# Layer 1 projection: normalisation on VectorE, third parts on GpSimd, variance products in separate row groups, memsets of the attention operands in another order

## The chip, the core and the metric

The kernel runs on one core of a Trainium2 chip, as one launch. Its time is the device time in microseconds; of the kernel before three runs are known. One execution was profiled.

## What is computed

The network has three layers: an attention with 16 heads of 8 channels over 4 x 1024 tokens of 128 channels, a gated delta-rule layer with a scan over tokens, and a mixture of 8 experts with two chosen per token. The kernel applies them with layer normalisations between. Only the first layer's projection is touched by the change:

```
q = split_heads(x @ Wq.T);  k = split_heads(x @ Wk.T);  v = split_heads(x @ Wv.T)
q_c = q - q.mean(-1);       k_c = k - k.mean(-1)
cov = einsum(q_c, k_c) / d
q_var = (q_c * q_c).sum(-1) / (d - 1);   k_var = (k_c * k_c).sum(-1) / (d - 1)
var = q_var k_var / d
attn = softmax(cov + var);  out = (attn @ v) @ Wo.T
```

Here x is the layer-normalised input, d is 8. The scores are one product with 9 rows per head, 8 of q_c and one of q_var.

## The kernel before

The function project_qkv goes over the 4096 tokens in 8 chunks of 512; chunk c is written (i, p) with c = 2 i + p, and p picks one of two buffers. The engines each run their own instruction list in order and meet at semaphores:

- **ScalarE** normalises four tiles of 128 tokens into xn, one chunk ahead (`normalise`, L248); then for its chunk it squares ps_q and ps_k (L285) and copies them to bf16 as first parts (L286), makes the first bf16 part of the variances of the chunk behind (`variance_part1`, L255), the second parts of q and k (L293) and of the variance (`variance_part2`, L259).
- **TensorE** turns xn into ps_x (`turn`, L306), projects q, k (L313) and V (L317), then sums the squares per head with a selector (`variances`, L325): w = 0 and w = 1 accumulate into the same 48 rows of ps_var.
- **VectorE** takes the statistics of the normalisation, makes the weights (`take_qkv_weights`, L411 to L418: centred per head, q scaled), copies ps_x to xnT (`take_turned`, L363), subtracts the first part from q and k (rest, L444) and from the variances (`variance_rest`, L374), takes V in four copies (`take_v`, L368), and makes the third bf16 parts of q, k (L454) and of the variances (`variance_part3`, L379).
- **GpSimd** clears constants and then the unused rows of the attention operands q_op[0..3] and k_op[0..3] (L235), and fills three rows of each k_op with ones (L239). It has nothing else to do in this function.
- **SyncE** issues the stores of the parts to memory (`store`, L473; `store_variances`, L481). Behind the stores of chunk 2 it waits until chunks 0 and 1 are stored and the operands cleared, and then issues the early loads of the first group of heads (`load_terms`, L523 and L527), which all go through the same queue as the stores.

ScalarE may write the parts of chunk c only when chunk c - 2 is stored: `wait_used(act, s_out[p], 32 * i)` stands ahead of L285. The order is the written one; a loop of two rounds carries chunks 2 to 5, chunks 0, 1, 6 and 7 stand outside it. After it a barrier ends the function, and attend starts. There VectorE takes row maxima from PSUM (L797) and GpSimd splits them in bf16 parts (`split_max`, L603 to L607), which go into the three rows of q_op that face the ones.

## Time and profile before

| | us |
|---|---|
| median of 3 runs | 1755.01 |
| lowest and highest run | 1751.46, 1756.98 |
| span of the profiled execution | 1754.1 |
| projection: first instruction to the start of attention | 76.0 |

The span goes from the first to the last instruction of the profiled execution; the page gives no other time for it. The projection is 4.3% of the span. In the rows below a line of the timeline gives start, duration (of all instructions merged into the line, from the first start to the last end), engine, source line, operation, what is written and read, the count, and in brackets the idle time ahead of it and who ended it. Two instructions of one engine overlap somewhat, so the distance of two starts is less than a duration.

### The profile page before, as it was taken

Reading aid. Unit: us, or ns where it says so; the run is one execution under the profiler, and the core shown is the slowest. Engines: PE = TensorE matmul, PEld = TensorE weight load, DVE = VectorE, ACT = ScalarE, POOL = GpSimd, SP = SyncE. Lnnn points to the kernel's source line nnn. Section 1 sums busy time; section 2 is a strip of 40 time slices with the busy share of each in tenths; the row PEclk is TensorE's granted clock in tenths of the full one; section 3 lists DMA queues with packets and bytes.
Section 4 is the critical chain, followed back from the end, with each engine's and each line's share of the span. In section 5 each row is a group of like instructions: output and inputs, shape, how many; then the busy total and the mean of one; then the engine's idle time right before and its main releaser. Section 6 shows DMA issues by size and latency. Waiting matters only on the chain. (4 is left out here: it accounts for less than half of the span.)

```text
span 1754.1 us, 43083 instructions
## 1 busy us (share of the span) xinstructions
PE 1429.0 (81%) x16319; PEld 850.3 (48%) x16328; DVE 1420.8 (81%) x2748; ACT 1021.0 (58%) x2129; POOL 330.0 (19%) x474
## 2 busy tenths in 40 slices
PE   6699999999999999999799958883510039969998
PEld 3235555545455555546479925641100014435997
DVE  7789999889999999973756569799999989986564
ACT  6448888888888888885546657512542210024564
POOL 7000000000000000000522510000000016555045
PEclk9779999999999999999899978897575569989999
DMA  4521111111111110002121237225224110011222
GB/s 125 159 63 34 33 33 33 33 33 33 33 33 33 33 33 3 4 3 73 68 71 13 27 83 180 58 49 155 60 52 119 41 55 0 1 42 43 60 21 25
DMA packets 88287, 90.02 MB, mean 51 GB/s; under 512 B 20592, under 2 KB 71728, under 8 KB 87568
## 3 DMA queue, kind: packets, MB, share of 16 engines
q1 hardware_dynamic: 73696, 77.20, 17.2%
q0 software_dynamic: 9856, 7.81, 3.0%
q8 instruction: 132, 2.16, 0.5%
q10 hardware_dynamic: 4528, 2.23, 0.5%
q14 instruction: 75, 0.61, 0.1%
HBM read 46.42 MB, written 29.77 MB: 43 GB/s over the span
## 5 line engine op out<-in xcount | busy, mean ns | idle before, releaser
L797 DVE TENSOR_REDUCE att_negmax<-att_ps_max 128x1 f32<-128x1024 f32 x512 | 621.1, 1223 | 73.4 <-PE att_ps_max L667 45.3
L785 ACT ACTIVATE att_probs<-att_ps_prob 128x512 f32<-128x512 f32 x1024 | 556.2, 595 | 135.4 <-PE att_ps_prob L682 132.1
L667 PE MATMUL att_ps_max<-av_k_op,av_q_op 81*32 81x512 bf16 x4096 | 410.5, 394 | 11.5 <-PEq L104 7.9
L682 PE MATMUL att_ps_prob<-av_q_op,av_k_op 99*32 99x512 bf16 x4096 | 404.3, 382 | 2.7 <-DMA av_q_op<-att_nm_parts 1.1
L699 PE MATMUL att_ps_acc<-att_probs,att_vq 128*32 128x256 f32 x4096 | 311.8, 379 | 0.0
L1246 PE MATMUL moe_moe_ps_up<-moe_moe_xgT,moe_moe_wbuf 128*128 x1328 | 178.4, 279 | 0.0
L682 PEld LDWEIGHTS att_ps_prob<-av_q_op,av_k_op 99*32 99x32 bf16 x4096 | 108.4, 95 | 141.9 <-ACT att_probs L785 84.5
L667 PEld LDWEIGHTS att_ps_max<-av_k_op,av_q_op 81*32 81x32 bf16 x4096 | 110.0, 97 | 134.4 <-DVE att_negmax L797 28.2
L699 PEld LDWEIGHTS att_ps_acc<-att_probs,att_vq 128*32 128x32 f32 x4096 | 127.2, 111 | 82.3 <-issue 0.5
L1246 PEld LDWEIGHTS moe_moe_ps_up<-moe_moe_xgT,moe_moe_wbuf 128*128 128x128 f32 x1328 | 164.6, 195 | 0.3 <-issue 0.2
L2493 PE MATMUL out_ps_k<-b_slots 128*128 128x512 bf16 x60 | 23.6, 393 | 150.4 <-PEq L104 142.8
L603 POOL CAST att_nm_parts<-att_nm_rows 16x128 bf16<-16x128 f32 x32 | 9.1, 284 | 639.3 <-ACT att_nm_rows L766 639.3
L2478 POOL TENSOR_TENSOR out_qS<-b_q,out_St 128x1024 f32<-128x1024 f32 x31 | 72.9, 2351 | 284.1 <-DVE out_St L2593 284.1
L2345 ACT ACTIVATE b_slots<-solve_state,solve_decay 128x32 f32<-128x32 f32 x128 | 45.0, 351 | 138.5 <-DVE solve_state L2329 138.5
L1323 ACT ACTIVATE moe_moe_gate<-moe_moe_ps_up 128x256 f32<-128x256 f32 x166 | 63.6, 383 | 91.2 <-PE moe_moe_ps_up L1246 91.2
L1516 DVE SCALAR_TENSOR_TENSOR moe_moe_y<-moe_moe_ps_y,moe_moe_xs,moe_moe_y 128x128 f32 x166 | 58.2, 350 | 58.3 <-issue 54.8
L1315 ACT ACTIVATE moe_moe_wbuf<-all_w_all 128x512 f32 x166 | 103.3, 622 | 0.5 <-issue 0.3
L1256 PE MATMUL moe_moe_ps_y<-all_w_all,moe_moe_hT 128*128 x664 | 101.7, 276 | 1.3 <-DVE moe_moe_y L1516 1.3
L1507 DVE TENSOR_TENSOR moe_moe_hT<-moe_moe_gate,moe_moe_ps_up 128x256 f32<-128x256 f32 x166 | 69.8, 421 | 38.5 <-PE moe_moe_ps_y L1256 31.1
L1256 PEld LDWEIGHTS moe_moe_ps_y<-all_w_all,moe_moe_hT 128*128 128x128 f32 x664 | 87.5, 192 | 2.1 <-issue 2.1
L2493 PEld LDWEIGHTS out_ps_k<-b_slots 128*128 128x128 bf16 x64 | 6.6, 103 | 161.3 <-issue 149.1
L2593 DVE TENSOR_TENSOR_SCAN out_St<-b_a,out_ps_k 128x1024 f32<-128x1024 f32 x31 | 70.9, 2287 | 1.1
(341 smaller groups left out, 2059.4 us busy)
## 6 DMA issues: line engine op xcount, KB each, us to landing
av_k_op<-terms_k SPq DMA_DIRECT2D x48, 216.0 KB
av_q_op<-terms_q SPq DMA_DIRECT2D x144, 72.0 KB
solve_dec_and_windows<-b_k_lane SPq DMA_DIRECT2D x16, 256.0 KB, 4.5
solve_dec_and_windows<-solve_Xw SPq DMA_DIRECT2D x16, 256.0 KB, 3.7
terms_q<-qkv_parts_q SPq DMA_DIRECT2D x8, 384.0 KB, 2.7
terms_k<-qkv_parts_k SPq DMA_DIRECT2D x8, 384.0 KB, 3.3
all_w_all<-in_f_w SPq DMA_DIRECT2D x24, 128.0 KB, 2.5
all_x<-in_a_x ACTq DMA_DIRECT2D x4, 512.0 KB, 7.4
```

Source lines behind the costliest of these rows:

```text
L667: mm = pe.matmul(ps_max[c * STRIP:(c + 1) * STRIP, n % 2, k * CH:(k + 1) * CH], q_op[s][0:R_ALL, qt // CT, h, at:at + STRIP], k_op[s][0:R_ ...
L682: mm = pe.matmul(ps_prob[c * STRIP:(c + 1) * STRIP, j % 2, :], k_op[s][0:R_END, h, at:at + STRIP], q_op[s][0:R_END, half, h, :], start=Tru ...
L699: mm = pe.matmul(ps_acc[half][32 * h:32 * h + 32, cols], vq[:, s % 2, kt, VW * h:VW * h + 32], probs[:, (GH * v + h) % PROBS, cols], start ...
L785: act.activation(probs[:, j % PROBS, :], ps_prob[:, j % 2, :], ACT.Exp).then_inc(s_exp, 1)
L797: dve.tensor_reduce(negmax[:, w % 2, a:a + 1], ps_max[:, n % 2, :], AX.X, ALU.max, negate=True).then_inc(s_maxed, 1)
L1246: mm = pe.matmul(ps_up[n % 3][:, i * P:(i + 1) * P], wbuf[:, n % 3, i * P:(i + 1) * P], xgT[:, bass.ds(row, P)], start=True, stop=True)
L1256: mm = pe.matmul(ps_y[n % 2][:, 0:P], hT[:, n % 3, i * P:(i + 1) * P], wall[:, bass.ds(at0 + (2 * F + i * P), P)], start=(i == 0), stop=(i ...
L1315: act.activation(wbuf[:, n % 3, :], wall[:, bass.ds(at0, 2 * F)], ACT.Copy).then_inc(s_wb, 1)
L1323: act.activation(gate[:, n % 3, :], ps_up[n % 3][:, 0:F], ACT.Silu).then_inc(s_silu, 1)
L1507: dve.tensor_tensor(hT[:, n % 3, :], gate[:, n % 3, :], ps_up[n % 3][:, F:2 * F], ALU.mult).then_inc(s_h, 1)
L2478: pool.tensor_tensor(qS[:, e % 2, :], q[:, b * S:(b + 1) * S], St[:, e % 2, :], ALU.mult).then_inc(s_qS, 1)
L2593: dve.tensor_tensor_scan(St[:, e % 2, :], a[:, tok], ps_k[e % 2][:, :], 0.0, ALU.mult, ALU.add).then_inc(s_S, 1)
```

## The change

- The four normalise instructions of each chunk move from ScalarE (activation with bias and scale) to VectorE (tensor_scalar, multiply and add). They now stand two chunks ahead: after the rests of chunk c those of chunk c + 2 are normalised; (0, 0) and (0, 1) stand around the weights.
- The third parts of q, k and the variances move from VectorE to GpSimd, which waits for the second parts.
- GpSimd clears only the operands of the first group and fills one k_op ahead; the other six clears stand one ahead of the third parts of each chunk 0 to 5. The other three fills stand in attend, ahead of the first `split_max`, and TensorE waits for them before the probabilities of groups 1 to 3.
- The two variance products write 32 and 16 rows of their own, at 64 p and 64 p + 32 of one bank, and no longer accumulate; both waits for squares stand ahead of them. The vparts and vrest buffers of the two p lie in rows 0 to 47 and 64 to 111.
- V is taken in one copy of 512 columns instead of four of 128.

The diff, with a declaration of a semaphore (s_set, in attend) left out:

```diff
@@ -143,12 +143,12 @@
         parts = [m.sb(f"parts_{w}", [P, 2, NPART, CH], BF16) for w in "qk"]
         square = [m.sb(f"square_{w}", [P, 2, CH]) for w in "qk"]
         rest = [m.sb(f"rest_{w}", [P, 2, CH]) for w in "qk"]
-        vparts = m.sb("vparts", [48, 2, NPART, CH], BF16)
-        vrest = m.sb("vrest", [48, 2, CH])
+        vparts = m.sb("vparts", [P, NPART, CH], BF16)
+        vrest = m.sb("vrest", [P, CH])
         ps_x = m.ps("ps_x", [P, CH])
         ps_qk = [[m.ps(f"ps_{w}{p}", [P, CH]) for p in range(2)] for w in "qk"]
         ps_v = m.ps("ps_v", [P, CH])
-        ps_var = [m.ps(f"ps_var{p}", [P, CH]) for p in range(2)]
+        ps_var = m.ps("ps_var", [P, CH])
 
         s_xn = m.sems("xn", 2)
         s_turn = m.sems("turned", 2)
@@ -189,7 +189,11 @@
         s_ln = m.sem("scales")
         block = m.block()
         groups = [slice(0, TB), slice(TB, NT)]
-        turned_qkv, turned_b, turned_o = ps_var[0], ps_x, ps_qk[0][0]
+        turned_qkv, turned_b, turned_o = ps_var, ps_x, ps_qk[0][0]
+
+        def rows_of(p):
+
+            return slice(64 * p, 64 * p + 48)
 
         def ahead(i, p):
 
@@ -229,34 +233,51 @@
 
             pool.memset(g.v1[:, :, :, D:VW], 1.0).then_inc(s_ones, 1)
 
-            n = 1
-            for op in (*g.q_op, *g.k_op):
-                pool.wait_ge(s_ones, n)
-                pool.memset(op[64:P, :, :].bitcast(mybir.dt.uint32), 0).then_inc(s_ones, 1)
-                n += 1
-            for op in g.k_op:
-                pool.wait_ge(s_ones, n)
-                pool.memset(op[R_MAX:R_END, :, :], 1.0).then_inc(s_ones, 1)
-                n += 1
+            ones = Count(pool, s_ones, 1)
+
+            def clear_rows(op):
+                ones.done(pool.memset(op[64:P, :, :].bitcast(mybir.dt.uint32), 0))
+
+            pool.wait_ge(s_ones, 1)
+            clear_rows(g.q_op[0])
+            clear_rows(g.k_op[0])
+            ones.done(pool.memset(g.k_op[0][R_MAX:R_END, :, :], 1.0))
+
+            def third_part(w, i, p):
+                pool.wait_ge(s_p2[w][p], i + 1)
+                pool.tensor_tensor(parts[w][:, p, 2, :], rest[w][:, p, :], parts[w][:, p, 1, :],
+                                   ALU.subtract).then_inc(s_p3[w][p], 1)
+
+            def variance_part3(i, p):
+                at = rows_of(p)
+                pool.wait_ge(s_v2[p], i + 1)
+                pool.tensor_tensor(vparts[at, 2, :], vrest[at, :], vparts[at, 1, :],
+                                   ALU.subtract).then_inc(s_v3[p], 1)
+
+            for c in range(NC_):
+                i, p = divmod(c, 2)
+                if c < 2 * (NQ - 1):
+                    clear_rows((g.q_op, g.k_op)[c % 2][1 + c // 2])
+                for w in range(2):
+                    third_part(w, i, p)
+                pool.wait_ge(s_p3[1][p], i + 1)
+                if c > 0:
+                    variance_part3(*behind(i, p))
+                    pool.wait_ge(s_v3[1 - p], i + p)
+            variance_part3(NC_ // 2 - 1, 1)
 
         @block.scalar
         def _(act):
-            def normalise(i, p):
-                wait_used(act, s_turn[p], i)
-                for t in range(CT):
-                    tile = (2 * i + p) * CT + t
-                    norm = act.activation(xn[:, p, t, :], g.x[:, bass.ds(tile, 1), :], ACT.Identity,
-                                         bias=g.nmr[:, bass.ds(tile, 1)], scale=g.rstd[:, bass.ds(tile, 1)])
-                norm.then_inc(s_xn[p], 1)
-
             def variance_part1(i, p):
+                at = rows_of(p)
                 act.wait_ge(s_var[p], i + 1)
                 wait_used(act, s_vst[p], 32 * i)
-                act.activation(vparts[:, p, 0, :], ps_var[p][0:48, :], ACT.Copy).then_inc(s_v1[p], 1)
+                act.activation(vparts[at, 0, :], ps_var[at, :], ACT.Copy).then_inc(s_v1[p], 1)
 
             def variance_part2(i, p):
+                at = rows_of(p)
                 act.wait_ge(s_vr[p], i + 1)
-                act.activation(vparts[:, p, 1, :], vrest[:, p, :], ACT.Copy).then_inc(s_v2[p], 1)
+                act.activation(vparts[at, 1, :], vrest[at, :], ACT.Copy).then_inc(s_v2[p], 1)
 
             def roots(i):
                 act.wait_ge(s_lnvar, i + 1)
@@ -269,15 +290,9 @@
             act.wait_ge(s_eps, 1)
             act.activation(warm[:, :], eps[:, :], ACT.Sqrt)
             roots(0)
-            act.wait_ge(s_ln, 1)
-            normalise(0, 0)
 
             def body(i, last):
                 for p in range(2):
-                    if is_second(i, p):
-                        act.wait_ge(s_ln, 2)
-                    if not (last and p == 1):
-                        normalise(*ahead(i, p))
                     wait_used(act, s_out[p], 32 * i)
                     for w in range(2):
                         act.wait_ge(s_proj[w][p], i + 1)
@@ -322,8 +337,10 @@
                 wait_used(pe, s_vr[p], i)
                 for w in range(2):
                     pe.wait_ge(s_sq[w][p], i + 1)
-                    mm = pe.matmul(ps_var[p][0:48, :], g.varsel[:, w, :], square[w][:, p, :],
-                                   start=(w == 0), stop=(w == 1))
+                for w in range(2):
+                    at, to = 64 * p + 32 * w, 64 * p + (32, 48)[w]
+                    mm = pe.matmul(ps_var[at:to, :], g.varsel[:, w, 32 * w:(32, 48)[w]], square[w][:, p, :],
+                                   start=True, stop=True)
                 mm.then_inc(s_var[p], 1)
 
             def turn_other_weights():
@@ -362,22 +379,24 @@
                 wait_used(dve, s_v[p], i)
                 dve.tensor_copy(xnT[:, p, :], ps_x[:, :]).then_inc(s_xnT[p], 1)
 
+            def normalise(i, p):
+                for t in range(CT):
+                    tile = (2 * i + p) * CT + t
+                    norm = dve.tensor_scalar(xn[:, p, t, :], g.x[:, bass.ds(tile, 1), :].rearrange("p o c -> p (o c)"),
+                                             g.rstd[:, bass.ds(tile, 1)], g.nmr[:, bass.ds(tile, 1)],
+                                             ALU.mult, ALU.add)
+                norm.then_inc(s_xn[p], 1)
+
             def take_v(i, p):
                 dve.wait_ge(s_v[p], i + 1)
-                for t in range(CT):
-                    took = dve.tensor_copy(g.v1[:, bass.ds((2 * i + p) * CT + t, 1), :, 0:D],
-                                          ps_v[:, t * P:(t + 1) * P].rearrange("p (h d) -> p h d", h=H))
-                took.then_inc(s_vout[p], 1)
+                dve.tensor_copy(g.v1[:, bass.ds((2 * i + p) * CT, CT), :, 0:D],
+                                ps_v[:, :].rearrange("p (t h d) -> p t h d", t=CT, h=H)).then_inc(s_vout[p], 1)
 
             def variance_rest(i, p):
+                at = rows_of(p)
                 dve.wait_ge(s_v1[p], i + 1)
-                dve.tensor_tensor(vrest[:, p, :], ps_var[p][0:48, :], vparts[:, p, 0, :],
+                dve.tensor_tensor(vrest[at, :], ps_var[at, :], vparts[at, 0, :],
                                   ALU.subtract).then_inc(s_vr[p], 1)
-
-            def variance_part3(i, p):
-                dve.wait_ge(s_v2[p], i + 1)
-                dve.tensor_tensor(vparts[:, p, 2, :], vrest[:, p, :], vparts[:, p, 1, :],
-                                  ALU.subtract).then_inc(s_v3[p], 1)
 
             chain = Count(dve, s_chain)
             spread = Count(dve, s_spread)
@@ -427,7 +446,10 @@
             stats(0)
             spreads(0)
             scales(0)
+            dve.wait_ge(s_ln, 1)
+            normalise(0, 0)
             take_qkv_weights()
+            normalise(0, 1)
             take_turned(0, 0)
             for b in range(1, B):
                 stats(b)
@@ -445,19 +467,15 @@
                                           ALU.subtract).then_inc(s_r[w][p], 1)
                     if is_first(i, p):
                         scales(1)
+                        dve.wait_ge(s_ln, 2)
+                    if not last:
+                        normalise(i + 1, p)
                     if not is_first(i, p):
                         variance_rest(*behind(i, p))
                     if not (last and p == 1):
                         take_v(*ahead(i, p))
-                    for w in range(2):
-                        dve.wait_ge(s_p2[w][p], i + 1)
-                        dve.tensor_tensor(parts[w][:, p, 2, :], rest[w][:, p, :], parts[w][:, p, 1, :],
-                                          ALU.subtract).then_inc(s_p3[w][p], 1)
-                    if not is_first(i, p):
-                        variance_part3(*behind(i, p))
             chunk_pairs(dve, body)
             variance_rest(NC_ // 2 - 1, 1)
-            variance_part3(NC_ // 2 - 1, 1)
             take_other_weights()
 
         @block.sync
@@ -479,7 +497,7 @@
                 sp.wait_ge(s_v3[p], i + 1)
                 for w in range(2):
                     sp.dma_start(terms[w][:, D].rearrange("i h t -> h i t"),
-                                 vparts[32 * w:32 * w + H, p, :, :]).then_inc(s_vst[p], 16)
+                                 vparts[64 * p + 32 * w:64 * p + 32 * w + H, :, :]).then_inc(s_vst[p], 16)
 
             for i, n in enumerate(names):
                 sp.dma_start(raw[:, i, :], ins[n]).then_inc(s_wqkv if i < 3 else s_wrest, 16)
@@ -503,7 +521,7 @@
                     for p in range(2):
                         sp.wait_ge(s_out[p], 32)
                         sp.wait_ge(s_vst[p], 32)
-                    sp.wait_ge(s_ones, 1 + 3 * NQ)
+                    sp.wait_ge(s_ones, 4)
                 if c >= 2:
                     for s, i in early[2 * (c - 2):2 * (c - 1)]:
                         load_terms(sp, g, scr, 0, s, i)
@@ -616,6 +635,13 @@
                                  g.v1[:, b * TB:(b + 1) * TB, s * GH:(s + 1) * GH, :].rearrange(
                                      "p t g r -> p t (g r)")).then_inc(s_vq, 1)
                 if u == 0:
+                    for s in range(1, NQ):
+                        if s == 1:
+                            pool.wait_ge(s_vq, 1)
+                        else:
+                            pool.wait_ge(s_set, s - 1)
+                        pool.memset(k_op[s][R_MAX:R_END, :, :], 1.0).then_inc(s_set, 1)
+                    pool.wait_ge(s_set, NQ - 1)
                     split_max(0)
                 split_max(2 * u + 1)
                 if u < B * NQ - 1:
@@ -673,6 +699,8 @@
             def scores_for_prob(b, s, j):
                 u = NQ * b + s
                 half, kt, h = j // STEPS, j % STEPS // GH, j % GH
+                if b == 0 and s > 0 and j == 0:
+                    pe.wait_ge(s_set, s)
                 if j % STEPS == 0:
                     pe.wait_ge(s_nmrow, 16 * NPART * (2 * u + half + 1))
                 if not (b == 0 and s == 0 and j < 2):
```

GpSimd's list from the memset of V's ones on. Before, up to the barrier:

```order
L230 MEMSET av_v 128x512
L235 MEMSET av_q_op 64x2048 x4
L235 MEMSET av_k_op 64x2048 x4
L239 MEMSET av_k_op 3x4096 x4
```

and now, the first eleven rows:

```order
L234 MEMSET av_v 128x512
L239 MEMSET av_q_op 64x2048
L239 MEMSET av_k_op 64x2048
L244 MEMSET av_k_op 3x4096
L239 MEMSET av_q_op 64x2048
L248 TENSOR_TENSOR qkv_parts_q<-qkv_rest_q,qkv_parts_q 128x512
L248 TENSOR_TENSOR qkv_parts_k<-qkv_rest_k,qkv_parts_k 128x512
L239 MEMSET av_k_op 64x2048
L248 TENSOR_TENSOR qkv_parts_q<-qkv_rest_q,qkv_parts_q 128x512
L248 TENSOR_TENSOR qkv_parts_k<-qkv_rest_k,qkv_parts_k 128x512
L254 TENSOR_TENSOR qkv_vparts<-qkv_vrest,qkv_vparts 48x512
```

The fill of 3 x 4096 has moved from the ninth to the third place, a clear stands ahead of the first third part, and 24 subtractions have come in.

VectorE at the start, from the scales on. Before:

```order
L406 SCALAR_TENSOR_TENSOR all_nmr<-qkv_msum,all_rstd 128x8
L411 COPY all_wT<-qkv_ps_var 128x128
L413 TENSOR_REDUCE qkv_headsum<-qkv_ps_var 128x32
L414 TENSOR_SCALAR qkv_headmean<-qkv_headsum 128x32
L415 TENSOR_TENSOR all_wT<-qkv_ps_var,qkv_headmean 128x2x16x8
L418 TENSOR_SCALAR all_wT<-all_wT 128x128
L363 COPY qkv_xnT<-qkv_ps_x 128x512
```

and now:

```order
L425 SCALAR_TENSOR_TENSOR all_nmr<-qkv_msum,all_rstd 128x8
L385 TENSOR_SCALAR qkv_xn<-all_x,all_rstd,all_nmr 128x128 x4
L430 COPY all_wT<-qkv_ps_var 128x128
L432 TENSOR_REDUCE qkv_headsum<-qkv_ps_var 128x32
L433 TENSOR_SCALAR qkv_headmean<-qkv_headsum 128x32
L434 TENSOR_TENSOR all_wT<-qkv_ps_var,qkv_headmean 128x2x16x8
L437 TENSOR_SCALAR all_wT<-all_wT 128x128
L385 TENSOR_SCALAR qkv_xn<-all_x,all_rstd,all_nmr 128x128 x4
L380 COPY qkv_xnT<-qkv_ps_x 128x512
```

Four tensor_scalars stand ahead of the weights and four behind them, ahead of the first xnT.

VectorE in chunk 1, between two copies of ps_x. Before:

```order
L444 TENSOR_TENSOR qkv_rest_q<-qkv_ps_q,qkv_parts_q 128x512
L444 TENSOR_TENSOR qkv_rest_k<-qkv_ps_k,qkv_parts_k 128x512
L374 TENSOR_TENSOR qkv_vrest<-qkv_ps_var,qkv_vparts 48x512
L368 COPY av_v<-qkv_ps_v 128x16x8 x4
L454 TENSOR_TENSOR qkv_parts_q<-qkv_rest_q,qkv_parts_q 128x512
L454 TENSOR_TENSOR qkv_parts_k<-qkv_rest_k,qkv_parts_k 128x512
L379 TENSOR_TENSOR qkv_vparts<-qkv_vrest,qkv_vparts 48x512
```

and now:

```order
L466 TENSOR_TENSOR qkv_rest_q<-qkv_ps_q,qkv_parts_q 128x512
L466 TENSOR_TENSOR qkv_rest_k<-qkv_ps_k,qkv_parts_k 128x512
L385 TENSOR_SCALAR qkv_xn<-all_x,all_rstd,all_nmr 128x128 x4
L398 TENSOR_TENSOR qkv_vrest<-qkv_ps_var,qkv_vparts 48x512
L392 COPY av_v<-qkv_ps_v 128x64x8
```

The four tensor_scalars stand between the rests of q and k and that of the variance; three subtractions and three copies have gone.

## Rows read from the trace of the kernel before

**Rows 1.** The page's first line.

```profile
span 1754.1 us, 43083 instructions
```

**Rows 2.** Timeline of one chunk, TensorE, ScalarE and VectorE.

```profile
30.05 0.66 PE L306 MATMUL qkv_ps_x<-all_ident,qkv_xn 128*128 128x128 f32 x4
...
31.65 1.12 PE L313 MATMUL qkv_ps_q<-qkv_xnT,all_wT 128*128 128x512 f32 x2 [0.94 <-DVE qkv_xnT L363]
...
33.42 0.63 ACT L259 ACTIVATE qkv_vparts<-qkv_vrest 48x512 bf16<-48x512 f32 x1
...
33.95 1.63 ACT L248 ACTIVATE qkv_xn<-all_x,all_nmr,all_rstd 128x128 f32 x4
34.45 1.06 PE L325 MATMUL qkv_ps_var<-qkv_square_q,all_varsel 128*48 128x512 f32 x2
...
35.49 0.57 ACT L285 ACTIVATE qkv_square_q<-qkv_ps_q 128x512 f32<-128x512 f32 x1
...
36.30 0.66 PE L306 MATMUL qkv_ps_x<-all_ident,qkv_xn 128*128 128x128 f32 x4
...
36.72 0.67 DVE L379 TENSOR_TENSOR qkv_vparts<-qkv_vrest,qkv_vparts 48x512 bf16<-48x512 f32 x1
```

**Rows 3.** Timeline of the start, VectorE, GpSimd and TensorE.

```profile
8.28 1.80 POOL L235 MEMSET av_q_op<- 64x2048 uint32 x1
8.30 0.17 DVE L406 SCALAR_TENSOR_TENSOR all_nmr<-qkv_msum,all_rstd 128x8 f32<-128x8 f32 x1
8.39 0.28 DVE L411 COPY all_wT<-qkv_ps_var 128x128 f32<-128x128 f32 x1
...
9.04 1.08 DVE L414 TENSOR_SCALAR qkv_headmean<-qkv_headsum 128x32 f32<-128x32 f32 x1
...
10.79 1.23 DVE L418 TENSOR_SCALAR all_wT<-all_wT 128x128 f32<-128x128 f32 x1
...
12.00 3.66 POOL L235 MEMSET av_q_op<- 64x2048 uint32 x2
...
12.20 2.05 PE L313 MATMUL qkv_ps_q<-qkv_xnT,all_wT 128*128 128x512 f32 x2 [0.87 <-DVE qkv_xnT L363]
```

**Rows 4.** Timeline at 1104 us, GpSimd and VectorE.

```profile
1103.73 1.10 POOL L2111 COPY b_q<-b_k_lane 128x512 f32<-128x512 f32 x1 [80.72 <-POOLq L104]
1104.16 0.73 DVE L2176 TENSOR_SCALAR b_sumsq<-b_sumsq 128x64 f32<-128x64 f32 x1 [1.03 <-ACT b_sumsq L2380]
1104.78 1.10 POOL L2111 COPY b_q<-b_k_lane 128x512 f32<-128x512 f32 x1
```

**Rows 5.** Groups by form, whole span: busy us, mean ns.

```profile
L1757 DVE TENSOR_SCALAR conv_y<-conv_u,all_conv 128x1024 f32<-128x1024 f32 x12 | 9.0, 748 | 2.1 <-ACT conv_u L1669 2.1
...
L239 POOL MEMSET av_k_op<- 3x4096 bf16 x4 | 14.0, 3506 | 0.2
...
L235 POOL MEMSET av_q_op<- 64x2048 uint32 x4 | 7.2, 1800 | 0.2
...
L2483 POOL TENSOR_TENSOR out_qS<-b_q,out_St 128x512 f32<-128x512 f32 x2 | 2.5, 1268 | 0.1
```

**Rows 6.** Timeline in attention, TensorE with four column groups.

```profile
118.39 0.62 PE L699 MATMUL att_ps_acc<-att_probs,att_vq 128*32 128x256 f32 x8
```

**Rows 7.** Timeline, SyncE's queue and ScalarE around the wait.

```profile
41.57 0.32 SPq L523 DMA_DIRECT2D av_k_op<-terms_k  x1
...
44.89 0.48 SPq L473 DMA_DIRECT2D terms_k<-qkv_parts_k  x1
...
52.33 0.60 ACT L285 ACTIVATE qkv_square_q<-qkv_ps_q 128x512 f32<-128x512 f32 x1 [3.95 <-DMA terms_k<-qkv_parts_k]
```

**Rows 8.** Timeline, end of the projection and GpSimd in attention.

```profile
71.83 0.68 DVE L379 TENSOR_TENSOR qkv_vparts<-qkv_vrest,qkv_vparts 48x512 bf16<-48x512 f32 x1 [0.70 <-ACT qkv_vparts L259]
...
76.02 0.96 POOL L593 MEMSET att_vq<- 128x1024 f32 x1 [38.69 <-POOLq L104]
...
96.95 0.28 POOL L603 CAST att_nm_parts<-att_nm_rows 16x128 bf16<-16x128 f32 x1 [19.49 <-ACT att_nm_rows L766]
```

More of the change, by code:

```diff
@@ L572, in attend @@
         s_vq = m.sem("v_staged")
+        s_set = m.sem("ones_set")
         s_pv = m.sem("pv")
```

## The prediction, made before the changed kernel ran

> **What bounds the kernel now.** I read the span first [rows 1], then the timeline of the first 76 us, the only stretch in which the edited code runs, apart from three memsets. The reader is to see four things there.
>
> First, one chunk of the projection costs 6.25 us: TensorE starts turning chunk 3 at 30.05 and chunk 4 at 36.30 [rows 2]. TensorE is the nearest to full: the turn, then a wait of 0.94 us until VectorE has copied ps_x, then projections and V until 34.45, then 1.85 us of variance products (34.45 to 36.30). ScalarE is also nearly full: its four normalise instructions take 1.54 us (33.95 to 35.49), and each of its 512-wide instructions starts about 0.53 us after the one before (33.42 to 33.95), so eight of these and the four are 5.8 of 6.25 us.
>
> Second, the start is a VectorE chain. The scales are ready at 8.47, and project(0, 0) starts at 12.20 when the weights and the first xnT are there [rows 3]. Two VectorE instructions in it are far too long: L414 writes 32 elements per partition in 1.08 us and L418 128 in 1.23 us. L414 ends at 10.12 and L418 at 12.02. GpSimd's memsets run 8.28 to 10.08 and so on every 1.86 us: both end just behind the end of a memset. A third case is at 1104.16, where a 64-wide tensor_scalar takes 0.73 us and ends at 1104.89, as GpSimd's copy ends at 1104.83 [rows 4]. So a VectorE tensor_scalar between two SBUF tensors waits until GpSimd's instruction in flight is done, and then slips in between two of GpSimd's, which start no later for it (12.00, 1104.78).
>
> Third, ScalarE waits 3.95 us before 52.33 for a store of chunk 3, issued at 44.89: the early loads were issued ahead of it from 41.57 on, behind which it lands late [rows 7]. From the end of variance part 3 of chunk 1 (36.72 + 0.67 = 37.4) to 52.33 is 14.9 us. It is a chain of transfers, so a faster chunk only waits longer here.
>
> Fourth, the tail: variance part 3 of chunk 7 ends at 72.5, and attention starts at 76.02 [rows 8]. That is 20.2 us after 52.33.
>
> **The change part by part.** The changed kernel has 32 tensor_scalars on VectorE, 24 third-part subtractions on GpSimd, and memsets in another order. Durations: a VectorE tensor_scalar of 1024 takes 0.75 us [rows 5], where a 512-wide subtraction takes 0.67 [rows 2], so it moves nearly two elements for one of the other. One of 128, undisturbed, is by that some 0.2 us, or 0.7 for four. A GpSimd subtraction of 512 takes 1.27 us by the nearest row (f32 out, here bf16), 1.2 from start to start; a q or k clear takes 1.8 us and a 3-row fill 3.5 us [rows 5]. With 48 partitions it takes as long as with 128, as on VectorE (0.67 for 48 x 512, [rows 2]).
>
> *Start.* normalise(0, 0), four tensor_scalars, now stands ahead of the weights on VectorE, ready at 8.47 inside the first clear. If one gets through at each boundary of GpSimd, the boundaries are 10.1 (clear q), 12.0 (clear k), 15.5 (the 3.5 us fill, now third instead of ninth) and 17.4 (clear q 1, moved ahead of the first third part). Thus xn is complete at 17.45. Behind it: copy and reduction 0.65 (8.39 to 9.04), headmean 0.25, subtraction 0.65 (10.12 to 10.79) [rows 3], scaling 0.2, then normalise(0, 1) 0.7 and the copy of ps_x 0.7, with GpSimd now idle: 20.6. project(0, 0) starts 8.4 us later than at 12.20. The bound from below: if all four pass at 10.1, headmean waits for clear k (12.5), the scaling for the fill (16.1), and the copy ends at 17.5: 5.3 later. I take 8.4 (one per boundary is what the three cases show).
>
> *First chunks.* Rest k of chunk c and ScalarE's second part of q end together, so normalise(c + 2) and GpSimd's subtraction of q start together. On VectorE the order is rest q, rest k, normalise(c + 2), variance rest(c - 1), take_v, next xnT; ScalarE's second variance part waits for the variance rest, and all of ScalarE's next chunk is behind it. That is a loop: four ScalarE instructions on the new chunk 2.0, rest k 0.65, normalise N, variance rest 0.6, second variance part 0.65, so 3.9 + N. GpSimd's round is variance 1.2, clear 1.8 (chunks 0 to 5), q 1.2, k 1.2. Counted from the second variance part, the clear ends at 3.1 while normalise is ready at 2.6; one VectorE instruction passes at 3.1, one after q at 4.4, one after k at 5.7, the last at 5.9. N = 3.3 and the chunk is 7.2 us, against 6.25. With N = 0.7 the loop is 4.6 and TensorE sets the pace: 6.25 less what the variance pair saves. The two products now write different groups of columns. The nearest row is L699: eight passes of 256 on four groups in 0.62 us [rows 6], where one 512-wide product of two passes takes half of 1.85 us, and eight such 256-wide passes in a row would take 1.85; I take 0.9 saved, so 5.3. The single take_v copy saves 0.2 on VectorE. Until the second variance part of chunk 1 is done, the loop runs from project(0, 0) as: normalise(2) done 12.6 after it, that of chunk 0 at 19.4, that of chunk 1 at 26.7; third part of it on GpSimd at 27.9. Before, the same point was 37.4 - 12.2 = 25.2. So 2.7 us more: less than two slow chunks give, since GpSimd does part 3 directly, where VectorE had it queued behind take_v and two third parts. The bound from below is -3.3 (pace 5.3, N = 0.7).
>
> *Middle.* The 14.9 us of transfers stay: the third part of chunk 3 ends some 4.5 us into it, and its store was issued some 7 us in (44.89). ScalarE would come back at 13.3, so it still waits. Price 0.
>
> *Tail.* From the stall's end: GpSimd has no clears left; chunk 5 still normalises chunk 7 (N = 2.9: passes after q and k). Then no normalise is left, rest of chunk 7 is no longer behind two third parts and take_v's three extra instructions, but the last third parts run one after another on GpSimd: q, k, variance 6, variance 7, ending 18.3 after the stall against 20.2. So -1.9; if normalise is undisturbed, -3.9. The half-speed stretch of TensorE after its idle time stays in both.
>
> *Attention.* The three other fills (10.5 us) start at 77.5 and end at 88; GpSimd next has work at 96.95 [rows 8]. VectorE only reduces from PSUM there, which no row shows disturbed by GpSimd. Cover gone, the cost would be 10.5 less the 19.5 us of idle time, so nothing either way. ScalarE's 32 normalise instructions go (1.54 us a chunk), which is hidden by the loop above.
>
> Sum against the span: +8.4 +2.7 +0 -1.9 = +9.2, so 1763.3 us of span. The span of 1754.1 stands 0.9 below the median of the runs, 1755.0, so the median should be 1764.
>
> The Trainium skill, "SBUF — State Buffer", section "Who interferes with whom", states that VectorE in a two-port mode and GpSimd exclude each other for a whole instruction, and that the order of issue decides who blocks. By it a waiting subtraction of GpSimd goes before VectorE's next tensor_scalar, which would give this sum; by the 0.75 us of an undisturbed 1024-wide row alone, four times 0.2 us, the time would be 1750. The two long rows of the start agree with the rule. [...]
>
> **Rivals.**
> 1. *One passes at each boundary* (the sum above): 1764. For it: in three cases out of three one passed and GpSimd's next start did not move; in the loop, register instructions stand between the four. Against: no row shows two queued ones. Chance 0.5.
> 2. *Two pass per boundary*: the start costs 6.5 (after 10.1 and 12.0 headmean waits for the fill, scaling for clear q 1), N about 1.8 and a chunk 5.7, so -2 in the first chunks and -3 in the tail: +1.5, 1756.5. Chance 0.2.
> 3. *All four pass* (not slower): VectorE keeps GpSimd out until its queue of tensor_scalars is empty. +5.3 -3.3 -3.9 = -1.9: 1753. It decides against rival 1 as soon as N is below 2.3, where the chunk is no longer than the 6.25 of before. Chance 0.15.
> 4. *The tensor_scalar with scales per partition does not wait at all*, only L414 and L418 do: the start costs 1.4, so 1.4 -3.3 -3.9 = -5.8: 1749. Against: the 0.75 us row has such scales and is fast, like the ones that wait. Chance 0.1.
> 5. *GpSimd's subtractions are slower than 1.27*, or the order of loads and stores makes the stall longer: 1768. Chance 0.05.
>
> **Numbers.** A difference under 0.3% (5.3 us) can hardly be told from none. Faster by more: most of rival 4 and a little of 3, 0.14. Within it: rivals 2 and 3 mostly, and the low edge of 1: 0.36. Slower: 0.5. Likeliest, 1764, its own range 1760 to 1767. The range for 8 in 10 leaves out 5 and most of 4: 1750 to 1767.
>
> **What the profile after would show.** Right: the first four tensor_scalars (L385) end at about 10.1, 12.0, 15.6 and 17.5; the first projection at about 20.5; L385 means near 0.8 us or more in the chunks; 7 us from turn to turn in chunks 2 to 4; a wait for the store of chunk 3 of about 1.5 us; the variance products paired, the second starting with the first; attention at 85. Wrong: L385 near 0.2 us throughout, or the four of the start together, or a pace of 5.3 us. Then the start alone decides, and the result is within the noise or a gain.

## The result and the profile after

The changed kernel takes 1762.06 us, the median of 8 runs from 1756.86 to 1764.89; the kernel before, run beside it, 1754.53 (1751.46 to 1756.98). The ratio is 1.0039, with a 95% interval from 1.0027 to 1.0052: slower by 0.4%, 7.5 us. The ratio is taken over all runs and can differ by a tenth of a per cent from that of the two medians. Each experiment below was run beside the kernel before too, whose median there lay between 1754.5 and 1756.9, so experiments are compared by their ratios rather than by their medians. The profiled executions differ by 7.4 us. One correction to the text ahead of the prediction: the network has four stages, attention, experts, the delta-rule layer and experts again. It changes nothing, since only the first projection is edited.

The page's first line after:

```profile
span 1761.5 us, 43070 instructions
```

**The start**, the timeline of VectorE, GpSimd and TensorE (start, duration, engine, line, operation), to be held against [rows 3]:

```profile
8.26 1.80 POOL L239 MEMSET av_q_op<- 64x2048 uint32 x1
8.57 3.53 DVE L385 TENSOR_SCALAR qkv_xn<-all_x,all_rstd,all_nmr 128x128 f32<-128x128 f32 x4
10.12 1.83 POOL L239 MEMSET av_k_op<- 64x2048 uint32 x1
12.01 3.54 POOL L244 MEMSET av_k_op<- 3x4096 bf16 x1
12.66 2.93 DVE L433 TENSOR_SCALAR qkv_headmean<-qkv_headsum 128x32 f32<-128x32 f32 x1
16.25 1.24 DVE L437 TENSOR_SCALAR all_wT<-all_wT 128x128 f32<-128x128 f32 x1
19.06 2.04 PE L328 MATMUL qkv_ps_q<-qkv_xnT,all_wT 128*128 128x512 f32 x2 [5.79 <-DVE qkv_xnT L380]
```

Four tensor_scalars span 3.53 us, where they alone would be some 1.1 (shown in the first experiment). L433, 32 elements wide, takes 2.93 us: it starts inside the fill of 12.01 and ends as the fill ends. TensorE waits 5.79 us, and the first projection starts 6.86 us later than at 12.20.

The parts of such a group, in the same view, cut narrowly. First the four of the start in two pairs, then the four of chunk 1 one by one with GpSimd's rows beside them:

```profile
8.57 1.64 DVE L385 TENSOR_SCALAR qkv_xn<-all_x,all_rstd,all_nmr 128x128 f32<-128x128 f32 x2
10.13 1.97 DVE L385 TENSOR_SCALAR qkv_xn<-all_x,all_rstd,all_nmr 128x128 f32<-128x128 f32 x2
...
34.15 0.34 DVE L385 TENSOR_SCALAR qkv_xn<-all_x,all_rstd,all_nmr 128x128 f32<-128x128 f32 x1
34.41 1.27 DVE L385 TENSOR_SCALAR qkv_xn<-all_x,all_rstd,all_nmr 128x128 f32<-128x128 f32 x1
34.45 1.16 POOL L248 TENSOR_TENSOR qkv_parts_q<-qkv_rest_q,qkv_parts_q 128x512 bf16<-128x512 f32 x1 [3.24 <-ACT qkv_parts_q L308]
35.56 1.15 POOL L248 TENSOR_TENSOR qkv_parts_k<-qkv_rest_k,qkv_parts_k 128x512 bf16<-128x512 f32 x1
35.60 1.19 DVE L385 TENSOR_SCALAR qkv_xn<-all_x,all_rstd,all_nmr 128x128 f32<-128x128 f32 x1
36.71 0.34 DVE L385 TENSOR_SCALAR qkv_xn<-all_x,all_rstd,all_nmr 128x128 f32<-128x128 f32 x1
```

Between GpSimd's two subtractions exactly one passes: 34.41 ends at 35.68, just behind the subtraction's end, and the next waits until 36.79. Between two memsets two pass: the first pair is done at 10.21, just behind the boundary at 10.1, and the second at 12.10, behind the boundary at 12.0. So the four are done at the second boundary, and not at the fourth.

**From chunk to chunk**, the turn on TensorE and the normalisation on VectorE (to be held against [rows 2]):

```profile
28.30 3.30 DVE L385 TENSOR_SCALAR qkv_xn<-all_x,all_rstd,all_nmr 128x128 f32<-128x128 f32 x4
31.66 0.66 PE L321 MATMUL qkv_ps_x<-all_ident,qkv_xn 128*128 128x128 f32 x4 [2.10 <-DVE qkv_xn L385]
34.15 2.89 DVE L385 TENSOR_SCALAR qkv_xn<-all_x,all_rstd,all_nmr 128x128 f32<-128x128 f32 x4
39.80 0.66 PE L321 MATMUL qkv_ps_x<-all_ident,qkv_xn 128*128 128x128 f32 x4
42.30 2.90 DVE L385 TENSOR_SCALAR qkv_xn<-all_x,all_rstd,all_nmr 128x128 f32 x4
49.31 1.95 DVE L385 TENSOR_SCALAR qkv_xn<-all_x,all_rstd,all_nmr 128x128 f32 x4
```

The normalisations start 5.85, 8.15, 7.01 and 5.8 us apart (the fifth is at 55.08). The prediction's loop gives 3.9 + N, so 6.8 for N = 2.9 and 5.9 for N = 1.95: it fits the last two. The first has no variance rest and no second variance part in it yet, 1.25 us less, which with N = 3.3 gives 5.95. The 8.15 has 1.35 us more than the loop gives, and the table of stretches says why (stretch, us, busy us and count of PE, PEld, DVE, ACT, POOL, then granted clock, DMA share, GB/s):

```profile
25.00:32.00 7.00, 4.20 (x19) 2.21 (x20) 6.93 (x11) 3.77 (x7) 4.08 (x3) 1.00 0.33 114
32.00:39.00 7.00, 6.22 (x17) 3.37 (x17) 5.88 (x10) 2.55 (x5) 2.81 (x3) 0.52 0.32 112
```

From 32 to 39 the granted clock is 0.52, so TensorE ran near its 1.2 GHz level, just after it had been idle 2.10 us ahead of the turn at 31.66. In the kernel before, the granted clock is 1.00 in every stretch from 13 to 58 us.

**The variance products** are paired: the first passes of both start together, the second passes follow together, and all is done by 45.1, some 1.0 us after the start. One product after the other they had taken 1.85 us [rows 2].

```profile
44.04 0.62 PE L342 MATMUL qkv_ps_var<-qkv_square_q,all_varsel 128*32 128x512 f32 x1
44.05 1.03 PE L342 MATMUL qkv_ps_var<-qkv_square_k,all_varsel 128*16 128x512 f32 x2
```

**The wait for the store**, SyncE's queue and ScalarE, to be held against [rows 7]:

```profile
48.27 0.43 SPq L499 DMA_DIRECT2D terms_k<-qkv_vparts  x1
50.27 0.32 SPq L541 DMA_DIRECT2D av_k_op<-terms_k  x1
53.60 0.48 SPq L491 DMA_DIRECT2D terms_k<-qkv_parts_k  x1
60.60 0.60 ACT L300 ACTIVATE qkv_square_q<-qkv_ps_q 128x512 f32<-128x512 f32 x1 [2.04 <-DMA terms_k<-qkv_parts_k]
```

**The end**, GpSimd, to be held against [rows 8]:

```profile
76.55 2.42 POOL L254 TENSOR_TENSOR qkv_vparts<-qkv_vrest,qkv_vparts 48x512 bf16<-48x512 f32 x2
82.08 0.96 POOL L612 MEMSET att_vq<- 128x1024 f32 x1 [3.12 <-POOLq L104]
83.58 10.64 POOL L643 MEMSET av_k_op<- 3x4096 bf16 x3
103.09 0.28 POOL L622 CAST att_nm_parts<-att_nm_rows 16x128 bf16<-16x128 f32 x1 [8.87 <-ACT att_nm_rows L794]
```

The late fills end at 94.2, and GpSimd still idles 8.87 us behind them: they are hidden.

From the same points in both traces comes the table (us; "moved" is the delay that has built up by then, "added" what the stage adds):

| point | before | after | moved | added | predicted |
|---|---|---|---|---|---|
| project(0, 0) starts | 12.20 | 19.06 | 6.9 | +6.9 | +8.4 |
| variance part 3 of chunk 1 ends | 37.39 | 47.88 | 10.5 | +3.6 | +2.7 |
| ScalarE back from the store | 52.33 | 60.60 | 8.3 | -2.2 | 0 |
| variance part 3 of chunk 7 ends | 72.51 | 78.97 | 6.5 | -1.8 | -1.9 |
| attention starts | 76.02 | 82.08 | 6.1 | -0.4 | 0 |
| end of the span | 1754.1 | 1761.5 | 7.4 | +1.3 | 0 |

The last 1.3 us lie in attention and behind it, where the code is the same but for the hidden fills. Over the profiled executions of all experiments, this remainder is between 1676 and 1681 us, whatever was edited. So a single profile places an edit by the start of attention, to some tenths; the medians say whether it lasts.

### The profile page after: what moved, and what is told of

It reads as the page before. It is cut to its first block and busy times, and to the rows that moved or that the text cites. A ratio compares the mean times of both kernels' runs of the same rounds, so it can differ in the third digit from the quotient of the medians.

```text
span 1761.5 us, 43070 instructions
## 1 busy us (share of the span) xinstructions
PE 1428.3 (81%) x16328; PEld 850.1 (48%) x16328; DVE 1428.0 (81%) x2732; ACT 1009.5 (57%) x2097; POOL 358.8 (20%) x498
```

## The experiments

The theory: GpSimd's instructions in flight hold VectorE's tensor_scalars back, at the start and in the chunks, and this sets the time. The rival: VectorE, with the normalisation added, is simply too full.

**Start without GpSimd's memsets.** They wait until the first xnT is there:

```diff
             pool.wait_ge(s_ones, 1)
+            pool.wait_ge(s_xnT[0], 1)
             clear_rows(g.q_op[0])
```

> The changed kernel, but GpSimd starts its clears and the fill only when the first xnT is copied. Theory 1 (a VectorE tensor_scalar between SBUF tensors waits for the GpSimd instruction in flight): the first four normalise instructions take about 1.1 us together instead of 3.5, headmean and the scaling of the weights 0.25 each instead of 2.9 and 1.2, the first projection starts near 13.5 instead of 19.1, attention 5 to 6 us earlier, time 1756 to 1757. Theory 2 (the start is late because VectorE has more instructions in a row there, whatever GpSimd does): first projection near 18 to 19, time as the changed kernel, 1762.

Measured: 1754.54 us, ratio to the kernel before 0.9992 (0.9980 to 1.0004); attention starts at 74.09, 8.0 us earlier than in the changed kernel. Its start:

```profile
8.60 1.11 DVE L386 TENSOR_SCALAR qkv_xn<-all_x,all_rstd,all_nmr 128x128 f32<-128x128 f32 x4
10.27 0.18 DVE L434 TENSOR_SCALAR qkv_headmean<-qkv_headsum 128x32 f32<-128x32 f32 x1
11.11 0.23 DVE L438 TENSOR_SCALAR all_wT<-all_wT 128x128 f32<-128x128 f32 x1
13.11 2.04 PE L329 MATMUL qkv_ps_q<-qkv_xnT,all_wT 128*128 128x512 f32 x2 [2.23 <-DVE qkv_xnT L381]
```

The same instructions on the same data: 1.11 us for 3.53, 0.18 for 2.93, 0.23 for 1.24. This shows the first half of the theory; VectorE's work is unchanged. The gain is larger than the 5.95 us of the start. Its next chunks:

```profile
21.20 0.18 DVE L426 SCALAR_TENSOR_TENSOR all_nmr<-qkv_msum,all_rstd 128x24 f32<-128x24 f32 x1
21.42 3.18 DVE L386 TENSOR_SCALAR qkv_xn<-all_x,all_rstd,all_nmr 128x128 f32<-128x128 f32 x4
27.16 2.91 DVE L386 TENSOR_SCALAR qkv_xn<-all_x,all_rstd,all_nmr 128x128 f32<-128x128 f32 x4
33.88 2.08 DVE L386 TENSOR_SCALAR qkv_xn<-all_x,all_rstd,all_nmr 128x128 f32 x4
37.49 1.15 POOL L255 TENSOR_TENSOR qkv_vparts<-qkv_vrest,qkv_vparts 48x512 bf16<-48x512 f32 x1 [0.49 <-ACT qkv_vparts L281]
```

From the first projection to the end of variance part 3 of chunk 1 it takes 38.64 - 13.11 = 25.5 us, against 28.8 in the changed kernel and 25.2 before. The 3.3 us fall into four pieces, read from the starts of the normalisation: 0.9 up to the first of them (8.31 for 9.24; of it 1.0 is L425, below), 0.1 in the next chunk, 1.4 in the one after (6.72 for 8.15, here at full clock), and 0.8 in the last (N of 2.08 for 2.90). Some of this is given back later: the clock falls here too, to 0.81 and 0.76 in the stretches of 36 to 40 and 40 to 44 us, and that chunk takes 7.51 us (turns at 36.02 and 43.53), and the wait for the store is 3.25 us instead of 2.04.

L425, the second instruction of the statistics, reads two operands from SBUF:

```profile
27.07 1.16 POOL L248 TENSOR_TENSOR qkv_parts_q<-qkv_rest_q,qkv_parts_q 128x512 bf16<-128x512 f32 x1 [9.66 <-ACT qkv_parts_q L308]
27.09 1.17 DVE L425 SCALAR_TENSOR_TENSOR all_nmr<-qkv_msum,all_rstd 128x24 f32<-128x24 f32 x1
```

That is the changed kernel: 24 elements take 1.17 us beside a subtraction on GpSimd. Without one it takes 0.18 (the row above), and at 8.30, beside a memset, it took 0.17 for 8 elements [rows 3]. By the Trainium skill, "SBUF — State Buffer", section "Who interferes with whom", such an instruction contends with a GpSimd instruction that reads SBUF and not with one that only writes it; these three rows agree.

**Third parts on GpSimd only when the normalisation is done.**

```diff
+                if i < NC_ // 2 - 1:
+                    pool.wait_ge(s_xn[p], i + 2)
                 for w in range(2):
                     third_part(w, i, p)
```

> The changed kernel, but GpSimd's third parts of chunk c wait until VectorE has normalised chunk c + 2. Theory 1: the start stays as slow (19.1), the normalise instructions of a chunk take 1.1 us (1.6 where a clear is in flight), a chunk takes 5.3 to 5.6 us where the clock of TensorE is full and no store is waited for, the third part of chunk 1 ends about 2 us earlier than in the changed kernel (46 instead of 47.9); part of it is lost again in the wait for the store of chunk 3. Time 1759 to 1761. Theory 2: GpSimd only starts later, so 1763 or more.

Measured: 1756.34 us, ratio 1.0010 (0.9996 to 1.0025); attention at 76.37. The start is as in the changed kernel (19.05), so all of the 5.7 us come from the chunks, more than expected.

```profile
27.30 1.12 DVE L387 TENSOR_SCALAR qkv_xn<-all_x,all_rstd,all_nmr 128x128 f32<-128x128 f32 x4
29.48 0.66 PE L323 MATMUL qkv_ps_x<-all_ident,qkv_xn 128*128 128x128 f32 x4
34.70 0.66 PE L323 MATMUL qkv_ps_x<-all_ident,qkv_xn 128*128 128x128 f32 x4
```

With N at 1.12, and 1.38 in the next chunk, TensorE doesn't wait for it, the clock stays up, and turns come 5.22 us apart, the next again at 39.92: the 5.3 that the prediction gave for its third rival. So the second half of the theory holds as well. It is not a removal of every collision: in the three chunks behind these, N is between 2.0 and 2.3, and the pace falls to 5.8 and 6.1 us (turns at 39.92, 45.71 and 51.85).

**Both together.** 

> Both delays in one kernel: GpSimd's first clears wait for the first xnT, and its third parts of chunk c for the normalised chunk c + 2. Theory 1 (exclusion, and both costs are its own): first projection at 13.1, as in the run with the quiet start, and the chunks at the pace of the run with the third parts behind normalise; the store of variances 1 is issued near 37 instead of 43.2, ScalarE comes back from the wait for the store of chunk 3 near 50.5, attention starts at 71 to 72, time 1751 to 1752. If the two delays buy the same microseconds twice (the wait for the store takes the second gain), attention starts at 73 to 74 and the time is 1753 to 1754.

Measured: 1752.13 us, ratio 0.9984 (0.9972 to 0.9995); attention at 71.46, 10.6 us earlier than in the changed kernel, as expected. The two waits together turn a loss of 0.39% into a small gain, with all the work on the same engines.

**Third parts back on VectorE**, normalisation still there: the rival's experiment. GpSimd keeps only the memsets. In VectorE's chunk, behind V:

```diff
+for w in range(2):
+    dve.wait_ge(s_p2[w][p], i + 1)
+    dve.tensor_tensor(parts[w][:, p, 2, :], rest[w][:, p, :], parts[w][:, p, 1, :],
+                      ALU.subtract).then_inc(s_p3[w][p], 1)
+if not is_first(i, p):
+    variance_part3(*behind(i, p))
```

> The changed kernel with the third parts of q, k and the variances back on VectorE; normalise stays there too. GpSimd has only the memsets. Theory 1: the start stays as slow (first projection at 19.1), but the four normalise instructions of a chunk take 1.1 to 1.6 us instead of 2 to 2.9; VectorE is busy some 6 us a chunk; time 1760 to 1763. Theory 2 (VectorE's load sets the time): some 1.9 us more VectorE work in each chunk than in the changed kernel, so 1766 or more.

Measured: 1767.79 us, ratio 1.0065 (1.0046 to 1.0084); attention at 88.65. This is what the rival expected and not what the theory did. The stretch of three chunks, and the wait in one of them (columns as above):

```profile
37.75:60.82 23.07, 15.99 (x63) 8.26 (x61) 20.18 (x35) 11.57 (x22) 5.67 (x3) 0.85 0.55 158
```

```profile
41.09 2.82 DVE L380 TENSOR_SCALAR qkv_xn<-all_x,all_rstd,all_nmr 128x128 f32 x4
48.18 2.07 PE L323 MATMUL qkv_ps_q<-qkv_xnT,all_wT 128*128 128x512 f32 x2 [3.56 <-DVE qkv_xnT L375]
49.36 1.11 DVE L380 TENSOR_SCALAR qkv_xn<-all_x,all_rstd,all_nmr 128x128 f32 x4
50.25 1.96 POOL L239 MEMSET av_q_op<- 64x2048 uint32 x1 [6.42 <-ACT qkv_parts_k L303]
```

VectorE is busy 20.2 of 23.1 us, the copy of ps_x comes up to 3.56 us late, and the clock falls behind it. The normalisation is still 2.6 to 2.8 us long four times of six, where a clear is in flight, so this run doesn't show the load alone. Nor does it make the rival the cause in the changed kernel: there each of the two added waits left VectorE's work as it was and by itself brought attention 8.0 and 5.7 us forward. But it shows that moving only the normalisation is worse than moving both: the third parts on GpSimd are what makes room for it.

**Normalisation back on ScalarE**, all else as changed; the four activations return to their old places on ScalarE (the added lines), and VectorE's go.

```diff
+if not (last and p == 1):
+    normalise(*ahead(i, p))
-if not last:
-    normalise(i + 1, p)
```

> The changed kernel with the normalise instructions back on ScalarE, in the places of the kernel before; third parts on GpSimd, paired variance products, single V copy and the order of the memsets stay. Theory 1: no VectorE instruction of the chunks can be held up by GpSimd; first projection at 12 to 13 (only headmean and scaling of the weights wait), a chunk near 5.8 us (ScalarE is full), attention at 74 to 76, time 1753 to 1755, no slower than the kernel before. Theory 2: the same, within 1 us, since VectorE has less to do. If it is above 1758, the loss lies in the third parts or the pairing, not in normalise.

Measured: 1752.10 us, ratio 0.9984 (0.9974 to 0.9995); attention at 72.62, and the first projection at 12.23. The kernel is faster than the one before by a little. So third parts on GpSimd, the single copy of V, the pairing and the new order of memsets together gain 3.4 us up to attention; the move of the normalisation alone costs 9.5 and turns the sum over.

```profile
49.76 0.60 ACT L314 ACTIVATE qkv_square_q<-qkv_ps_q 128x512 f32<-128x512 f32 x1 [3.17 <-DMA terms_k<-qkv_parts_k]
55.42 1.11 PE L335 MATMUL qkv_ps_x<-all_ident,qkv_xn 128*128 128x128 f32 x4 [2.90 <-ACT qkv_xn L275]
```

**The pairing undone** on top of it: both products accumulate into the same 48 rows again.

```diff
-at, to = 64 * p + 32 * w, 64 * p + (32, 48)[w]
-mm = pe.matmul(ps_var[at:to, :], g.varsel[:, w, 32 * w:(32, 48)[w]], ..., start=True, stop=True)
+mm = pe.matmul(ps_var[64 * p:64 * p + 48, :], g.varsel[:, w, :], ..., start=(w == 0), stop=(w == 1))
```

> The kernel with normalise on ScalarE and third parts on GpSimd, but the two variance products accumulate into 48 rows again, one after the other (the rows still at 64 p). It prices the pairing: 0.85 us more TensorE work a chunk. Where TensorE sets the pace (5.3 to 5.8 us a chunk there) attention starts 3 to 5 us later than 72.7; if ScalarE sets it (5.8 us busy a chunk), less than 2 us later. Time 1754 to 1757.

Measured: 1751.70 us, ratio 0.9983 (0.9971 to 0.9995); attention at 70.99, 1.6 us earlier instead of 3 to 5 later. A miss:

```profile
49.83 0.60 ACT L314 ACTIVATE qkv_square_q<-qkv_ps_q 128x512 f32<-128x512 f32 x1 [2.22 <-DMA terms_k<-qkv_parts_k]
55.49 0.66 PE L335 MATMUL qkv_ps_x<-all_ident,qkv_xn 128*128 128x128 f32 x4 [1.27 <-ACT qkv_xn L275]
```

ScalarE comes back from the store at the same time, 49.83 and 49.76. What the pair saves goes into that wait (3.17 us with the pair, 2.22 without), and TensorE, done sooner, idles 2.90 us instead of 1.27; its turn then takes 1.11 us instead of 0.66. With the pair the granted clock is 0.50 from 55 to 61 us, without it 1.00 up to 67. That this is the whole 1.6 us was not shown by itself.

**The store wait taken away**, by one line: chunks 2, 3 and 4 issue one of the three early loads each, where chunk 2 had issued two and chunk 3 one.

```diff
-for s, i in early[2 * (c - 2):2 * (c - 1)]:
+for s, i in early[c - 2:c - 1]:
```

It was tried on four kernels. On the kernel before: 

> The kernel before with one early load per chunk instead of two and one, nothing else. Theory: the wait of 3.95 us before 52.33 and the half-clock stretch behind it shrink; attention starts 2 to 4 us earlier than 76.0, time 1751 to 1753. Rival: the wait moves on, no change, 1755.

Measured: 1751.34 us, ratio 0.9975 (0.9964 to 0.9986); attention at 72.15, 3.9 us earlier. ScalarE no longer waits for this store; the row that answers to the 3.95 us of [rows 7] has nothing behind it:

```profile
42.95 0.49 SPq L473 DMA_DIRECT2D terms_k<-qkv_parts_k  x1
48.12 0.60 ACT L285 ACTIVATE qkv_square_q<-qkv_ps_q 128x512 f32<-128x512 f32 x1
```

On the changed kernel with both waits: 

> The kernel with both delays, and one early load of a group per chunk (behind chunks 2, 3 and 4) instead of two and one, so that the store of chunk 3 has 432 KB ahead of it instead of 864 KB. Theory: the wait of ScalarE for this store (2.5 to 3.3 us in the runs so far) shrinks by 2 us or goes, attention starts 1.5 to 3 us earlier, near 69; time 1749 to 1750. Rival: the queue is full anyway from there to the end of the stage, the wait only moves to the next chunk, and attention starts within 0.5 us of the kernel without it.

Measured: 1751.64 us, ratio 0.9967 (0.9951 to 0.9982); attention at 69.48, 2.0 earlier than without it.

On the two with the normalisation on ScalarE, products in turn: 

> Normalise on ScalarE, third parts on GpSimd, variance products one after the other, and one early load per chunk. From the run with serial products: the pace stays 6.1 us a chunk (TensorE), the wait of 2.2 us for the store of chunk 3 goes, attention starts near 68.5 to 69 instead of 71.0; time 1748 to 1750. If the pace then runs into the stores again, 70 and 1751.

and paired: 

> The same with the two variance products paired, which only now can pay: the pace is 5.5 to 6.0 us a chunk (ScalarE 5.8 us busy), so attention starts 1.5 to 2.5 us before the kernel with serial products, at 66.5 to 67.5, if no store is waited for; time 1746 to 1748. If the stores cannot follow this pace, ScalarE waits for them and the two start attention within 1 us of each other: then the pairing is worth nothing in this stage.

Measured: 1748.71 us, ratio 0.9959 (0.9945 to 0.9973), attention at 69.40; and 1747.41 us, ratio 0.9958 (0.9941 to 0.9975), attention at 67.99. The pairing is now worth 1.4 us up to attention in one profile of each; by the whole kernel's time the two can't be told apart. These two beat both kernels, by 0.4% and 0.8%.

In the paired one the turns come 5.5 to 6.1 us apart from 23.26 to 52.18, and from the second on TensorE waits 0.2 to 0.8 us for ScalarE's normalisation ahead of each: that sets its pace now.

## Why the prediction held, and where it didn't

1. **What bounds it.** The mechanism on which the sum rests, a tensor_scalar that waits for GpSimd's instruction in flight, is shown: 2.93 us for 0.18 with the fill there and away.
2. **Start, +8.4: too large by 1.5.** The step that failed is "one gets through at each boundary". Two of the four passed at 10.1 and the rest at 12.0, so headmean waited for the fill (15.59) and the scaling for the next clear (17.49). That is the sequence of rival 2, which gave 6.5; measured 6.9. Between the subtractions of the first chunks one passed each time, as in rival 1. A second size in this step was off: an undisturbed tensor_scalar of 128 takes 0.34 us and four take 1.11, not 0.2 and 0.7.
3. **First chunks, +2.7: too small by 0.9.** The loop held closely: the normalisation of chunk 0 was done 12.5 us after the first projection (predicted 12.6), the second variance part of chunk 0 19.4 after it (38.45, where part 3 starts; predicted 19.4), that of chunk 1 27.7 after it (46.72) against 26.7. The miss is one chunk, 8.15 us long: its N was 2.9, not 3.3, and some 1.4 us came from TensorE at its lower clock, which the sum had nowhere. GpSimd's subtraction of 1.16 us, 1.11 from start to start, was taken as 1.27 and 1.2.
4. **Middle, 0: off by 2.2.** "It is a chain of transfers, so a faster chunk only waits longer" missed that the chain's own start moves. The variance store of chunk 1 was issued 0.4 us after its part was ready instead of 1.5, and the early loads 2.4 us after it instead of 4.2 [rows 7]. The stores of q and k went out 3 us ahead of it (44.89), where they had come just before it. That this is the cause is read from the queue and wasn't tried by itself. The wait was 2.04 us, with 1.5 predicted, but this agreement is luck: the store let ScalarE go 12.7 us after variance part 3 of chunk 1 and not 14.9, and ScalarE was ready 10.7 us after it and not 13.3.
5. **Tail, -1.9:** measured -1.8, 18.4 us after the stall for 18.3. The sum rested on N = 2.9 for chunk 7, and N was 1.95 (63.30). By the prediction's own scale, 2 us between N = 2.9 and 0.7, that should have gained another 0.9 us; it didn't, and no run shows where it went, so the agreement is partly luck. The pace named, 7 us from turn to turn in chunks 2 to 4, held for none: the turns come 8.14, 5.45 and 6.07 us apart. From the fourth normalisation in the chunks on N was about 2, with GpSimd idle for 0.18 us ahead of its subtraction of q at 49.92; that more gets through in this gap is an inference.
6. **The variance pair** saves 0.9 us of TensorE a chunk, as sized. The row of L699 that sized it shows no change of width, though: its neighbours write 32 columns too, while the pair stands behind products of 128 columns; only the pair itself, 1.0 us against 1.85, shows what is left with that change. The fills in attention are hidden, as said. That the pair bought nothing while the store set the pace was not said.
7. **The sum.** The misses are -1.5, +0.9, -2.2, +0.1 and -0.4 (the barrier): 3.1 us less than predicted at the start of attention (82.1, where 85 was named), of which the remainder gives 1.3 back. So 1762 lies close to 1764, with the same sign, partly because errors cancel: the start was that of rival 2, the first chunks those of rival 1, and the later ones, with N from 1.95 to 2.09, nearer to rival 2 and its 1.8.

What stays open: why two pass between memsets and one between subtractions, and what decides over the clock in this stretch (below). GpSimd's records leave 0.06 us between the memsets (10.06 to 10.12) and nothing between the subtractions (35.61 and 35.56), but the memsets also only write; no run separates the two.

## What to carry to other kernels

Before work moves to VectorE as tensor_scalars between SBUF tensors, look at what GpSimd has in flight at that moment: a 32-element instruction can cost nearly as much as the longest GpSimd instruction beside it (2.93 us beside a fill of 3.54). Where the order is free, let GpSimd wait until the short VectorE chain is through; here two waits gave some 10 us, with no work moved. Before an engine's time is saved, find the wait that absorbs it: in the profiles the pair of products brought attention no earlier until one line spread the loads that held up a store.

## What the runs showed of the hardware

- The exclusion works both ways, to a small extent: a clear on GpSimd that is 1.80 us otherwise took 1.96 at 50.25 while the normalisation of 49.36 was running, and the subtraction of q at 49.92 in the changed kernel 1.26 instead of 1.16, beside the normalisation of 49.31.
- A short gap can be enough: in the 0.06 us between two memsets, two waiting instructions of 128 elements got through.
- A store's latency depends on what was issued ahead of it in the same queue: 7.0 us from issue to ScalarE's release behind two early loads (53.60 to 60.60), against under 5.2 us (42.95 to 48.12) with one.
- TensorE's granted clock fell to the lower level, 1.2 GHz, behind idle times of 2.10 us (changed kernel, 31.66) and 2.90 us (normalisation on ScalarE, 55.42), but also behind 1.39 us (changed kernel, 59.27, and quiet start, 38.06) and behind 1.11 us (both waits, 54.02). It stayed up behind 1.39 us at 47.30 in the changed kernel and behind 1.27 us in the kernel with the products in turn. The length of one idle time alone doesn't tell. Such a fall cost 1.4 us in the one chunk where it could be held against the same chunk without it.
